# Edge counts in six planes of 4 bits, and one-hot rows of five edge tiles at a time

## The chip, the cores and the metric

The kernel runs on one core of one Trainium2 chip. A core has five engines that work side by side, each through its own instructions in order: TensorE (PE; matmuls into PSUM), VectorE (DVE), ScalarE (ACT), GpSimd (POOL) and SyncE (SP, which here only issues DMAs). They wait for each other through semaphores. The metric is the device time of one execution in microseconds (us). The change is timed against the kernel before.

## The reference

`x` is 1250 nodes by 512 features. It passes a graph attention layer and a small per-row network, each behind a layer norm and with a residual. There are 20,000 edges, sorted by destination, 4 heads of width 512, and every weight is 512 x 512 per head:

```python
q = (x @ Wq + bq).reshape(n, H, OUT_DIM)          # k and v likewise
alpha = einsum('ehc,ehc->eh', q[dst], k[src]) / sqrt(OUT_DIM)
ex = exp(alpha - segment_max(alpha, dst)[dst])
attn = ex / segment_sum(ex, dst)[dst]
agg = segment_sum(attn[:, :, None] * v[src], dst).reshape(n, HC)
x_attn = agg + x @ Wskip + bskip
x_lin = x_attn @ Wlin + blin
h = x_lin + x_attn[:, :OUT_DIM]                   # layer norm with gamma, beta; then x + that
```

The second part (`ffn`) decodes a few columns of each row, runs a tiny network on them and adds to some columns.

## The kernel before

The attention is dense: for each head all 1250 x 1250 scores are made, and each is weighted by the number of edges between the two nodes. So the kernel needs a matrix of edge counts, `count`, 125 destinations by 1250 sources for each of ten windows of destinations (`NT` = 10, `R` = 125).

**Counts.** Since edges are sorted, the edges of one window of destinations lie in about 16 of the 160 edge tiles of 125 edges; with a margin of two on both sides `window(d)` has 20 tiles (18 for the first and the last window), 196 in all. For each tile VectorE makes two one-hot matrices in bf16, one edge per partition: `onehot_src` (125 x 417, line 649) and `onehot_dst` (125 x 125, line 652). TensorE multiplies them (line 1107) and adds up in the PSUM bank `ps_s`. The 1250 sources are folded on 417 columns by weights: a source of the second third counts 256, one of the last third 65536, so each sum holds three counts of 8 bits. ScalarE copies the sums to `packed` as integers (line 485) and writes the four bytes out by four instructions (line 490): three planes of `count`, and the top byte, which only serves to see an overflow. Each leaves a row sum in `planesum`; if the total over all bytes is not 20,000, a slow branch counts again, which this data does not take.

**Products.** Three weight products per head (`p` = 0 to 11: kinds G, M, K) fold the weights into each other. A weight (1 MB) is loaded by SP into one of two buffers `stage` (line 320), split into a high part by ScalarE (`split_hi`, line 477) and a low part by VectorE for even weights (`split_lo`, line 638) or by GpSimd for odd ones (line 389). A product is four chunks (`i`) of twelve matmuls (lines 1023 to 1025). Behind each chunk ScalarE copies the high part (`save_product_hi`, line 506) and VectorE subtracts (`save_product`, line 675, or line 669 or 671 for the kind K); GpSimd stores G and M in DRAM (line 381).

**How the two are woven.** While product `p` runs, the counts of window `p + 1` are made, a quarter behind each chunk. The order is written out by hand. TensorE: chunk `i`, for `i` = 0 some bias rows (`uv_parts`, `bias_rows`), then the counts of part `i` (`count_part`), which wait for the one-hots. VectorE: the one-hots of part `i` (`onehots`, 5 tiles), then `save_product` of chunk `i`, after chunk 1 also `split_lo` of the next product. The one-hots have a ring of 6 tiles. ScalarE: `split_hi` of the next product's odd weight, the copy of chunk 0, the even weight, the copies of chunks 1 to 3, and then `save_counts` of the window just finished. Product 0 is preceded by the counts of window 0 and also makes the layer norm's statistics; between products 1 and 2 the normed `x` is transposed (`xT`, line 761).

**Order of SP's queue.** Two edge loads, the first two weights, the biases `bcol` (line 322), `x` into `acc` (line 323), `blin` spread over 125 partitions into `srow_bc` (line 324), then the weights 2 to 19, each when its buffer has been split. After the last product (`prod_done`) follow `gbuf` and `mbuf`, the first stored products. VectorE waits for `bcol` and `blin` by one semaphore, `bias_in`, before it prepares the bias columns (lines 708 to 711), for which `uv_parts` waits on TensorE.

After the products come ten tiles of the skip product, and then four heads of scores, softmax and outputs; the last part also does the network on rows.

## Time and profile before

| | |
|---|---|
| median of 3 runs | 1200.63 us (1200.16 to 1201.26) |
| profiled execution, first to last instruction (span) | 1199.3 us |
| TensorE busy | 1112.3 us (93%) |
| VectorE busy | 592.5 us (49%) |
| ScalarE busy | 328.9 us (27%) |
| GpSimd busy | 172.5 us (14%) |
| stage of the products and counts | about 0 to 280 us |

Of the profiled execution the page gives only the span; what lies around it is taken as the 1.3 us by which the runs' median is longer. A busy TensorE is not TensorE at its peak: the ends of matmuls are modelled, and short waits are covered by them. So what paces a stage is read from the chain of waits and from the starts of instructions. Durations of neighbouring instructions of one engine overlap by some 0.1 us; the distance of starts is what one costs.

### The profile page before, as it was taken

To read this page: it belongs to the slowest core of one execution; us is meant where nothing else is said; L and a number is where in the kernel's file an instruction comes from. 1 tells how busy PE (TensorE), PEld (TensorE's weight loads), DVE (VectorE), ACT (ScalarE), POOL (GpSimd) and SP (SyncE) were. 2 spreads that over 40 slices of the span, in tenths; PEclk is the share of its full clock that TensorE was granted. 3 is DMA by queue.
4 is the path that set the end of the run, shared out by engine and by line. 5 is a ranking of instruction groups with operands and counts; after the bars stand their busy time and mean duration, and the time that the engine had idled before them with its cause. 6 is when DMAs were issued, how large, how long until landed. Compare 5 with 4: busy or idle time off the path is not lost.

```text
span 1199.3 us, 14798 instructions
## 1 busy us (share of the span) xinstructions
PE 1112.3 (93%) x5666; PEld 896.2 (75%) x5666; DVE 592.5 (49%) x1534; ACT 328.9 (27%) x512; POOL 172.5 (14%) x286
## 2 busy tenths in 40 slices
PE   4599899999999999999999999999999999999971
PEld 2376666677888888888888888888888888887750
DVE  5677888635324333423434332333433235566766
ACT  2164233420122322212223221231322133223220
POOL 2222312230000000000000000000000002543555
PEclk9799899999999999999999999999999999999985
DMA  5442635353001001000100100010010001000101
GB/s 181 145 160 71 193 123 196 120 176 142 1 1 70 1 1 71 1 2 1 71 1 1 70 1 2 1 71 1 1 71 1 1 3 42 11 24 18 35 25 44
DMA packets 13653, 64.41 MB, mean 54 GB/s; under 512 B 1387, under 2 KB 1780, under 8 KB 10001
## 3 DMA queue, kind: packets, MB, share of 16 engines
q1 hardware_dynamic: 8977, 46.67, 11.4%
q0 software_dynamic: 4608, 16.78, 3.7%
q8 instruction: 50, 0.82, 0.3%
q14 instruction: 18, 0.15, 0.0%
HBM read 44.11 MB, written 19.34 MB: 53 GB/s over the span
## 4 chain that ended last, share of the span: by engine, by line
PE 65%; DVE 17%; issue 7%; ACT 5%; POOL 2%; SPq 2%; DMA 2%; POOLq 0%; DVEq 0%; ACTq 0%
PE ps_o L1025 7%; PE ps_o L1023 7%; PE ps_o L1024 7%; PE ps_r L1023 6%; PE ps_r L1024 6%; PE ps_r L1025 6%; PE ps_s L1025 5%; PE ps_s L1024 5%; PE ps_s L1023 5%; DVE onehot_src L649 3%; PE ps_t L1230 3%; SPq L324 2%; DMA stage<-in_Wlin 2%; PE ps_s L1107 1%; DVE opnd_lo L638 1%
## 5 line engine op out<-in xcount | busy, mean ns | idle before, releaser
L1023 PE MATMUL ps_s<-xT_hi,tT 128*125 128x512 f32 (+1 forms) x480 | 175.9, 366 | 0.1
L1024 PE MATMUL ps_s<-xT_lo,tT 128*125 128x512 f32 (+1 forms) x480 | 171.0, 356 | 0.0
L1025 PE MATMUL ps_s<-xT_hi,tT 128*125 128x512 f32 (+1 forms) x480 | 170.9, 356 | 0.0
L1023 PE MATMUL ps_o<-y,pT 125*125 125x512 f32 x400 | 160.3, 401 | 0.0
L1025 PE MATMUL ps_o<-y,pT 125*125 125x512 f32 x400 | 160.0, 400 | 0.0
L1024 PE MATMUL ps_o<-y,pT 125*125 125x512 f32 x400 | 158.7, 397 | 0.0
L603 ACT ACTIVATE prob<-prob,nbias 125x1250 f32<-125x1250 f32 x40 | 53.7, 1342 | 256.1 <-DVE nbias L988 256.1
L980 DVE CUSTOM_DVE_ANT_0 prob<-ps_s,maskb 125x1250 f32<-125x1250 f32 x40 | 58.2, 1456 | 120.0 <-issue 120.0
L558 ACT ACTIVATE pT<-ps_t 125x500 fp32r<-125x500 f32 (+1 forms) x120 | 57.6, 515 | 209.1 <-PE ps_t L1230 209.1
L846 DVE TENSOR_TENSOR pT<-ps_t,pT 125x500 fp32r<-125x500 f32 (+1 forms) x120 | 67.2, 588 | 94.1 <-ACT pT L558 94.1
L420 POOL MEMSET row_mask<- 18x1 f32 x1 | 0.1, 88 | 737.8 <-DMA xz<-in_mlp_w 737.8
L1023 PEld LDWEIGHTS ps_s<-xT_hi,tT 128*125 128x125 f32 x480 | 90.4, 188 | 16.3 <-issue 1.7
L1025 PEld LDWEIGHTS ps_s<-xT_hi,tT 128*125 128x125 f32 x480 | 90.3, 188 | 15.0
L1024 PEld LDWEIGHTS ps_s<-xT_lo,tT 128*125 128x125 f32 x480 | 90.2, 188 | 14.0
L649 DVE TENSOR_SCALAR onehot_src<-node_id,edge_p 125x417 bf16<-125x417 f16 x196 | 99.0, 505 | 1.3 <-PE ps_s L1107 1.3
L1023 PE MATMUL ps_r<-xT_hi,gbuf 128*128 128x250 f32 x320 | 90.1, 282 | 1.0 <-issue 0.9
L1024 PE MATMUL ps_r<-xT_lo,gbuf 128*128 128x250 f32 x320 | 89.5, 280 | 0.0
L1025 PEld LDWEIGHTS ps_o<-y,pT 125*125 125x125 f32 x400 | 74.9, 187 | 19.4
L1025 PE MATMUL ps_r<-xT_hi,gbuf 128*128 128x250 f32 x320 | 89.2, 279 | 0.0
L1024 PEld LDWEIGHTS ps_o<-y,pT 125*125 125x125 f32 x400 | 75.4, 188 | 18.0
L1023 PEld LDWEIGHTS ps_o<-y,pT 125*125 125x125 f32 x400 | 75.1, 188 | 17.9 <-issue 0.9
L1107 PE MATMUL ps_s<-onehot_src,onehot_dst 125*125 125x417 bf16 x196 | 58.0, 387 | 25.2 <-DVE onehot_dst L652 22.0
(237 smaller groups left out, 1989.0 us busy)
## 6 DMA issues: line engine op xcount, KB each, us to landing
products<-prod_parts POOLq DMA_DIRECT2D x32, 512.0 KB, 3.6
gbuf<-products SPq DMA_DIRECT2D x4, 2048.0 KB, 7.7
mbuf<-products SPq DMA_DIRECT2D x4, 2048.0 KB, 7.9
stage<-in_Wq SPq DMA_DIRECT2D x4, 1024.0 KB, 7.5
stage<-in_Wk SPq DMA_DIRECT2D x4, 1024.0 KB, 5.8
stage<-in_Wv SPq DMA_DIRECT2D x4, 1024.0 KB, 4.8
stage<-in_Wlin SPq DMA_DIRECT2D x4, 1024.0 KB, 6.0
stage<-in_Wskip SPq DMA_DIRECT2D x4, 1024.0 KB, 5.8
```

What stands on the lines that cost most here:

```text
L324: sp.dma_start(srow_bc[0:R, :], blin.partition_broadcast(R)).then_inc(bias_in, 16)
L558: nc.scalar.activation(pT[d % 2][0:R, 0, a:a + w, :], ps_t[0:R, (3 * d + j) % 2, 0:w * R].rearrange("p (k r) -> p k r", k=w), ACT.Copy).th ...
L603: nc.scalar.activation(prob[d % 2][0:R, :], prob[d % 2][0:R, :], ACT.Exp, scale=SCALE, bias=nbias[0:R, d:d + 1]).then_inc(exp_done, 1)
L638: nc.vector.tensor_tensor(opnd[n % 4][1][:], stage[0][:], opnd[n % 4][0][:].bitcast(F32), ALU.subtract).then_inc(split_ready[0], 1)
L649: nc.vector.tensor_scalar(onehot_src[i % RING][0:R, 0:NP], node_id[0:R, 0:NP], edge_p[0:R, 0, t:t + 1], edge_p[0:R, 1, t:t + 1], ALU.is_eq ...
L846: nc.vector.tensor_tensor(pT[d % 2][0:R, 1, a:a + w, :], ps_t[0:R, (3 * d + j) % 2, 0:w * R].rearrange("p (k r) -> p k r", k=w), pT[d % 2] ...
L980: nc.vector.tensor_tensor_reduce(prob[d % 2][0:R, :], ps_s[0:R, 0:N], maskb[0:R, :], 1.0, -0.1 * MASKED, ALU.subtract, ALU.max, top[0:R, d ...
L1023: nc.tensor.matmul(out_, a[0], b[0], start=start, stop=False)
L1024: nc.tensor.matmul(out_, a[0], b[1], start=False, stop=False)
L1025: return nc.tensor.matmul(out_, a[1], b[0], start=False, stop=stop)
L1107: nc.tensor.matmul(ps_s[0:R, 0:NP], onehot_dst[n % RING][0:R, :], onehot_src[n % RING][0:R, 0:NP], start=(t == window(d)[0]), stop=(t == w ...
L1230: ins = nc.tensor.transpose(ps_t[0:R, (3 * d + j) % 2, R * k:R * k + R], prob[d % 2][0:R, R * (a + k):R * (a + k) + R], ident[0:R, 0:R])
```

## The change

Counts are held in six planes of 4 bits: the sources are folded on 209 columns with weights 1, 16, 256 and so on, so `onehot_src` is 125 x 209 per tile and a count matmul has 209 columns. The one-hots of a whole part (4 or 5 tiles) are made by three VectorE instructions that take two tensors each, with repeated operands: compare for the destinations (now 128 wide), compare for the sources, and a multiplication of the destinations by the edge's weight, which now sits on that side. The ring holds three such parts. The sums are taken apart on two engines: ScalarE packs (`pack_counts`), VectorE makes the even and the odd digits by two instructions (`digits`), and ScalarE writes three planes by one instruction each time and sums the top byte (`save_counts`), now between the copies of chunks 0 and 1 of the next product. The preparation of the edge numbers is rewritten. The load of `blin` stands behind the last product, with a semaphore of its own (`blin_in`), since its buffer now overlays one that the products use.

```diff
-RING = 6
+RING = 3
+BATCH = 5
-PLANES = 3
+PLANES = 6
+SUMS = 3
@@ sync
-                    sp.dma_start(srow_bc[0:R, :], blin.partition_broadcast(R)).then_inc(bias_in, 16)
             sp.wait_ge(prod_done, 12 * H)
+            sp.dma_start(srow_bc[0:R, :], blin.partition_broadcast(R)).then_inc(blin_in, 16)
@@ scalar
+            def pack_counts(d):
+                act.wait_ge(onehot_used, parts_before(d + 1))
+                if d:
+                    act.wait_ge(nibbles_ready, d)
+                    act.wait_ge(count_saved, SUMS * d)
+                nc.scalar.activation(packed[0:R, :], ps_s[0:R, 0:NP], ACT.Copy).then_inc(packed_ready, 1)
             def save_counts(d):
-                nc.scalar.activation(packed[0:R, 0:NP], ps_s[0:R, 0:NP], ACT.Copy).then_inc(packed_ready, 1)
-                act.wait_ge(packed_ready, d + 1)
-                planes = packed[0:R, 0:NP].bitcast(U8).rearrange("p (n b) -> p b n", b=4)
-                for b in range(PLANES + 1):
-                    to = count[0:R, d, NP * b:NP * b + NP] if b < PLANES else onehot_src[0][0:R, NP + 1:2 * NP + 1]
-                    nc.scalar.activation(to, planes[:, b, :], ACT.Copy,
-                                         accum_out=planesum[0:R, d, b:b + 1]).then_inc(count_saved, 1)
+                act.wait_ge(nibbles_ready, d + 1)
+                planes = count[0:R, d, :].rearrange("p (b two n) -> p two b n", two=2, n=NP)
+                for half in range(2):
+                    digits = nibble[half][0:R, :].bitcast(U8).rearrange("p (n b) -> p b n", b=4)
+                    nc.scalar.activation(planes[:, half], digits[:, 0:PLANES // 2, :], ACT.Copy,
+                                         accum_out=planesum[0:R, d, half:half + 1]).then_inc(count_saved, 1)
...
             for p in range(3 * H):
                 for i in range(KC):
+                    if i == 1 and p < NT:
+                        save_counts(p)
...
                 if p + 1 < NT:
-                    save_counts(p + 1)
+                    pack_counts(p + 1)
@@ vector
-            def onehots(d, some):
-                for t in some:
-                    i = made[0]
-                    if i >= RING:
-                        dve.wait_ge(onehot_used, i - RING + 1)
-                    nc.vector.tensor_scalar(onehot_src[i % RING][0:R, 0:NP], node_id[0:R, 0:NP],
-                                            edge_p[0:R, 0, t:t + 1], edge_p[0:R, 1, t:t + 1],
-                                            ALU.is_equal, ALU.mult)
-                    nc.vector.tensor_scalar(onehot_dst[i % RING][0:R, :], node_id[0:R, R * d:R * d + R],
-                                            edge_f[0:R, 1, t:t + 1], None, ALU.is_equal).then_inc(onehot_ready, 1)
-                    made[0] += 1
+            def onehots(d, i):
...
+                if made[0] >= RING:
+                    dve.wait_ge(onehot_used, made[0] - RING + 1)
...
+                nc.vector.tensor_tensor(onehot_dst[b][0:R, 0:n, :],
+                                        node_id[0:R, R * d:R * d + P].unsqueeze(1).broadcast_to([R, n, P]),
+                                        edge_h[0:R, 1, t0:t0 + n].unsqueeze(2).broadcast_to([R, n, P]),
+                                        ALU.is_equal).then_inc(dve_step, 1)
+                nc.vector.tensor_tensor(onehot_src[0:R, b, 0:n, :],
+                                        node_id[0:R, 0:NP].unsqueeze(1).broadcast_to([R, n, NP]),
+                                        edge_h[0:R, 0, t0:t0 + n].unsqueeze(2).broadcast_to([R, n, NP]),
+                                        ALU.is_equal)
+                dve.wait_ge(dve_step, steps[0])
+                nc.vector.tensor_tensor(onehot_dst[b][0:R, 0:n, :], onehot_dst[b][0:R, 0:n, :],
+                                        weight[0:R, t0:t0 + n].unsqueeze(2).broadcast_to([R, n, P]),
+                                        ALU.mult).then_inc(onehot_ready, 1)
+            def digits(d):
+                dve.wait_ge(packed_ready, d + 1)
+                if d:
+                    dve.wait_ge(count_saved, SUMS * d)
+                nc.vector.tensor_scalar(nibble[0][0:R, :], packed[0:R, :], NIBBLES, None, ALU.bitwise_and)
+                nc.vector.tensor_scalar(nibble[1][0:R, :], packed[0:R, :], 4, NIBBLES, ALU.logical_shift_right,
+                                        ALU.bitwise_and).then_inc(nibbles_ready, 1)
@@ tensor
-                for t in part(d, i):
-                    n = used[0]
-                    pe.wait_ge(onehot_ready, n + 1)
-                    nc.tensor.matmul(ps_s[0:R, 0:NP], onehot_dst[n % RING][0:R, :], onehot_src[n % RING][0:R, 0:NP],
+                pe.wait_ge(onehot_ready, used[0] + 1)
...
+                for j, t in enumerate(part(d, i)):
+                    ins = nc.tensor.matmul(ps_s[:, 0:NP], onehot_dst[b][0:R, j, :], onehot_src[0:R, b, j, :],
```

VectorE where product 3 begins, before: the subtraction of the last chunk of product 2, the five one-hot pairs of window 4's first part, and the subtraction of product 3's first chunk (`prod_parts<-ps_t`).

```order
L669 COPY acc<-ps_r 128x512
L649 TENSOR_SCALAR onehot_src_93<-node_id,edge_p 125x417
L652 TENSOR_SCALAR onehot_dst_99<-node_id,edge_f 125x125
L649 TENSOR_SCALAR onehot_src_94<-node_id,edge_p 125x417
L652 TENSOR_SCALAR onehot_dst_100<-node_id,edge_f 125x125
L649 TENSOR_SCALAR onehot_src_95<-node_id,edge_p 125x417
L652 TENSOR_SCALAR onehot_dst_101<-node_id,edge_f 125x125
L649 TENSOR_SCALAR onehot_src_96<-node_id,edge_p 125x417
L652 TENSOR_SCALAR onehot_dst_102<-node_id,edge_f 125x125
L649 TENSOR_SCALAR onehot_src_97<-node_id,edge_p 125x417
L652 TENSOR_SCALAR onehot_dst_103<-node_id,edge_f 125x125
L675 TENSOR_TENSOR prod_parts<-ps_t,prod_parts 128x512
```

The same place on VectorE in the changed kernel (line 715 is the former 669, line 721 the former 675):

```order
L715 COPY acc<-ps_r 128x512
L698 TENSOR_SCALAR nibble_104<-packed 125x209
L699 TENSOR_SCALAR nibble_105<-packed 125x209
L680 TENSOR_TENSOR onehot_dst_95<-node_id,edge_h 125x640
L684 TENSOR_TENSOR onehot_src<-node_id,edge_h 125x1045
L689 TENSOR_TENSOR onehot_dst_95<-onehot_dst_95,weight 125x640
L721 TENSOR_TENSOR prod_parts<-ps_t,prod_parts 128x512
```

Ten one-hot instructions have become three, and the two digit instructions of window 3 stand in front of them.

ScalarE where product 4 begins, before: the copy of product 3's last chunk (`prod_parts<-ps_r`), the counts of window 4, the odd weight's split (`opnd_hi<-stage_91`), and the copies of product 4's chunks.

```order
L506 ACTIVATE prod_parts<-ps_r 128x512
L485 ACTIVATE packed<-ps_s 125x417
L490 ACTIVATE count,planesum<-packed 125x417 x3
L490 ACTIVATE onehot_src_93,planesum<-packed 125x417
L477 ACTIVATE opnd_hi<-stage_91 128x2048
L506 ACTIVATE prod_parts<-ps_t 128x512 x2
L506 ACTIVATE prod_parts<-ps_o 128x512
```

The same place on ScalarE in the changed kernel:

```order
L531 ACTIVATE prod_parts<-ps_r 128x512
L504 ACTIVATE packed<-ps_s 125x209
L496 ACTIVATE opnd_hi<-stage_91 128x2048
L531 ACTIVATE prod_parts<-ps_t 128x512
L512 ACTIVATE count,planesum<-nibble_104 125x3x209
L512 ACTIVATE count,planesum<-nibble_105 125x3x209
L515 ACTIVATE spill,planesum<-packed 125x209
L531 ACTIVATE prod_parts<-ps_t 128x512
```

Of the counting only the packing still stands in front of the weight's split, behind which GpSimd's line 389 (now 408) starts; the rest has moved behind the copy of chunk 0.

## Rows read from the trace of the kernel before

**Rows 1.** The page's chain that ended last: shares of the span by engine.

```profile
PE 65%; DVE 17%; issue 7%; ACT 5%; POOL 2%; SPq 2%; DMA 2%; POOLq 0%; DVEq 0%; ACTq 0%
```

**Rows 2.** The chain of waits by line, 60 to 290 us.

```profile
by line: DVE onehot_src L649 13.5%; PE ps_s L1107 6.9%; DVE opnd_lo L638 5.7%; PE ps_t L1023 5.5%; PE ps_r L1025 5.4%; PE ps_r L1023 5.3%; PE ps_r L1024 5.3%; PE ps_t L1025 5.2%; PE ps_t L1024 5.2%; issue 4.5%; DVE onehot_dst L652 3.9%; PE 
```

**Rows 3.** Busy time by windows: engines' us, granted clock, DMA share, GB/s.

```profile
120.00:150.00 30.00, 26.11 (x99) 18.16 (x98) 25.27 (x66) 7.82 (x16) 11.32 (x8) 0.89 0.60 195
```

**Rows 4.** Groups by line, 0 to 420 us: busy us, mean ns | idle before.

```profile
L649 DVE TENSOR_SCALAR onehot_src<-node_id,edge_p 125x417 bf16<-125x417 f16 x196 | 99.0, 505 | 1.3 <-PE ps_s L1107 1.3
L1107 PE MATMUL ps_s<-onehot_src,onehot_dst 125*125 125x417 bf16 x196 | 58.0, 387 | 25.2 <-DVE onehot_dst L652 22.0
L652 DVE TENSOR_SCALAR onehot_dst<-node_id,edge_f 125x125 bf16<-125x125 f16 x196 | 54.0, 275 | 0.0
...
L490 ACT ACTIVATE count<-packed 125x417 uint16<-125x417 uint8 x30 | 16.2, 543 | 0.3
```

**Rows 5.** The chain of waits, 195 to 210 us: start us, us, what.

```profile
199.23 0.89 PE ps_s L1107 x5
...
202.89 0.61 ACT prod_parts L506
...
204.28 2.20 DVE opnd_lo L638
...
207.88 0.30 DVE onehot_src L649
208.18 0.16 DVE onehot_dst L652
```

**Rows 6.** Timeline of TensorE, first matmuls of chunks: start us, us, what.

```profile
108.64 0.52 PE L1023 MATMUL ps_r<-opnd_hi 128*128 128x512 f32 x1
...
199.80 0.55 PE L1023 MATMUL ps_t<-opnd_hi 128*128 128x512 f32 x1
...
203.43 0.55 PE L1023 MATMUL ps_o<-opnd_hi 128*128 128x512 f32 x1
...
228.18 0.54 PE L1023 MATMUL ps_r<-opnd_hi 128*128 128x512 f32 x1
```

**Rows 7.** Timeline of GpSimd and VectorE in product 4.

```profile
138.94 4.53 POOL L389 TENSOR_TENSOR opnd_lo<-stage,opnd_hi 128x2048 fp32r<-128x2048 f32 x1 [3.20 <-ACT opnd_hi L477]
...
140.05 3.56 DVE L649 TENSOR_SCALAR onehot_src<-node_id,edge_p 125x417 bf16<-125x417 f16 x1
```

**Rows 8.** Timeline of GpSimd and VectorE near the end.

```profile
1153.58 1.29 POOL L452 TENSOR_TENSOR acc<-xz,acc 125x512 f32<-125x512 f32 x1
1153.60 1.35 DVE L897 SCALAR_TENSOR_TENSOR ones<-xz,bits_w 125x64 f32<-125x64 f32 x1
```

**Rows 9.** The chain of waits, 60 to 290 us.

```profile
71.78 0.84 PE ps_t L1046 x8
...
86.63 5.96 DVE xT_lo L761 x10
```

**Rows 10.** Timeline of SP's queue at the start.

```profile
3.32 19.39 SPq L324 DMA_DIRECT2D srow_bc<-in_blin  x1
22.76 1.89 SPq L320 DMA_DIRECT2D stage<-in_Wv  x1
```

**Rows 11.** The chain of waits, 0 to 70 us.

```profile
24.70 18.15 DMA stage<-in_Wlin
```

**Rows 12.** Windows of 1 us; the last three columns: granted clock, DMA share, GB/s.

```profile
16.00:17.00 1.00, 0.00 (x0) 0.00 (x0) 1.00 (x1) 0.00 (x0) 1.00 (x1) 1.00 0.33 127
...
28.00:29.00 1.00, 0.00 (x0) 0.00 (x0) 0.00 (x0) 0.00 (x0) 0.00 (x0) 1.00 1.06 231
```

**Rows 13.** TensorE's waits, 0 to 290 us: us, times, longest.

```profile
PE ps_s L1068 <- DVE bsum L711: 14.5, 1, 14.5
```

**Rows 14.** Timeline of VectorE at the start.

```profile
4.50 0.52 DVE L684 TENSOR_SCALAR plane<-edge_f 125x160 f32<-125x160 f32 x2
```

**Rows 15.** The tile of blin: ns min/median/max, first and last start us.

```profile
L787 DVE TENSOR_TENSOR srow_bc<-ps_r,srow_bc x1: 680/680/680, 280.0 to 280.0; 125x512 f32<-125x512 f32 x1
```

More of the change, by code:

```diff
@@ L102, in graph_layer @@
         xT = [put(f"xT_{s}", [P, KC, N], F32R) for s in ("hi", "lo")]
-        count = put("count", [P, NT, PLANES * NP + 1], U16)
+        count = put("count", [P, NT, PLANES * NP], U16)
         acc = put("acc", [P, NT, D], F32)
@@ L141, in graph_layer @@
         prod = [prod_parts[:, s] for s in range(2)]
-        onehot_src = [put(f"onehot_src{i}", [P, N if i == 0 else NP + 1], BF16) for i in range(RING)]
-        onehot_dst = [put(f"onehot_dst{i}", [P, R], BF16) for i in range(RING)]
-        node_id = put("node_id", [P, N], F16)
+        onehot_src = put("onehot_src", [P, RING, BATCH, NP], BF16)
+        onehot_dst = [put(f"onehot_dst{i}", [P, BATCH, P], BF16) for i in range(RING)]
+        node_id = put("node_id", [P, N + P - R + 1], F16)
         edge_i = put("edge_i", [P, 2, ET], I32)
         edge_f = put("edge_f", [P, 2, ET], F32)
-        edge_p = put("edge_p", [P, 2, ET], F32)
-        plane = [put(f"plane{i}", [P, ET], F32) for i in range(2)]
-        packed = put("packed", [P, NP + 1], I32)
+        at_plane = put("at_plane", [P, ET], F32)
+        edge_h = put("edge_h", [P, 2, ET], F16)
+        weight = put("weight", [P, ET], BF16)
+        packed = put("packed", [P, NP], I32)
+        nibble = [put(f"nibble{i}", [P, NP], I32) for i in range(2)]
+        spill = put("spill", [P, NP], BF16)
         bcol = put("bcol", [P, 4, H * KC], F32)
@@ L680, in _ @@
             link(nc.vector.tensor_copy(edge_f[0:R], edge_i[0:R]))
-            source = edge_f[0:R, 0, :]
-            for i in range(2):
-                link(nc.vector.tensor_scalar(plane[i][0:R, :], source, float(NP * (i + 1)), None, ALU.is_ge))
-            link(nc.vector.scalar_tensor_tensor(out=edge_p[0:R, 0, :], in0=plane[0][0:R, :], scalar=-float(NP),
-                                                in1=source, op0=ALU.mult, op1=ALU.add))
-            link(nc.vector.scalar_tensor_tensor(out=edge_p[0:R, 0, :], in0=plane[1][0:R, :], scalar=-float(NP),
-                                                in1=edge_p[0:R, 0, :], op0=ALU.mult, op1=ALU.add))
-            link(nc.vector.tensor_scalar(edge_p[0:R, 1, :], plane[0][0:R, :], 255.0, 1.0, ALU.mult, ALU.add))
-            link(nc.vector.scalar_tensor_tensor(out=edge_p[0:R, 1, :], in0=plane[1][0:R, :], scalar=65280.0,
-                                                in1=edge_p[0:R, 1, :], op0=ALU.mult, op1=ALU.add))
-            dve.wait_ge(ids_ready, 1)
-            half = len(window(0)) // 2
-            onehots(0, window(0)[0:half])
+            source, place = edge_f[0:R, 0, :], at_plane[0:R, :]
+            link(nc.vector.tensor_scalar(place, source, -float(NP // 2), 1.0 / NP, ALU.add, ALU.mult))
+            link(nc.vector.tensor_scalar(place, place, ROUND, None, ALU.add))
+            link(nc.vector.tensor_scalar(place, place, ROUND, None, ALU.subtract))
+            nc.vector.scalar_tensor_tensor(out=edge_h[0:R, 0, :], in0=place, scalar=-float(NP), in1=source,
+                                           op0=ALU.mult, op1=ALU.add)
+            nc.vector.tensor_copy(edge_h[0:R, 1, :], edge_f[0:R, 1, :])
+            link(nc.vector.tensor_scalar(weight_i[0:R, :], place, 4 * 2.0 ** 23, ONE_BITS, ALU.mult, ALU.add))
+            link(nc.vector.tensor_copy(weight[0:R, :], weight_i[0:R, :].bitcast(F32)))
+            dve.wait_ge(ids_ready, 1)
+            for i in range(2):
+                onehots(0, i)
             split_lo(0)
-            onehots(0, window(0)[half:])
-            dve.wait_ge(bias_in, 32)
+            for i in range(2, KC):
+                onehots(0, i)
+            dve.wait_ge(bias_in, 16)
             dve.wait_ge(pool_step, 6)
@@ L729, in _ @@
                 for i in range(KC):
+                    if i == 0 and p < NT:
+                        digits(p)
                     if p + 1 < NT:
-                        onehots(p + 1, part(p + 1, i))
+                        onehots(p + 1, i)
                     save_product(p, [i])
@@ L1175, in step @@
                         for c, w in COLS:
[L1176 to L1177 removed]
+                            ins = nc.tensor.matmul(ps_s[0:R, c:c + w], onehot_dst[0][0:R, 0, 0:R],
+                                                   again_src[0:R, c:c + w], start=start, stop=stop)
                         ins.then_inc(again_used, 1)
```

58 lines of the change are left out of this document (37 added, 21 removed).

## The prediction

> **What bounds the kernel now.** I read the page's chain of waits first. TensorE carries 65% of it, VectorE 17%, and the one-hot rows of line 649 are the largest VectorE entry [rows 1]. The change touches only the first 280 us, so the second view is the chain of 60 to 290 us by line: there the one-hot builds are the largest item of all, 13.5% (line 649) plus 3.9% (line 652) of 230 us, some 40 us, and the count matmuls that eat them 6.9%, 16 us [rows 2]. This is where the reader is to look: in the products stage VectorE and TensorE pace each other, chunk by chunk.
>
> The loop of one chunk is read from the chain between 195 and 210 us [rows 5] and from chunk starts in the timeline [rows 6]. TensorE: 5 counts (0.89 us) and 12 matmuls of a product chunk; chunk starts 199.80 and 203.43 lie 3.63 us apart, so the chunk itself is 2.74. VectorE: when the chunk is done (202.87) ScalarE copies it, VectorE subtracts, and 1.4 us after the chunk's end it is free (204.28); then it builds the next five one-hot pairs at 0.30 + 0.16 = 0.46 us each, 2.33 us. So the counts of the next chunk can start 1.4 + 2.33 = 3.73 us after the last chunk's end, and TensorE asks for them after 3.63. The two are level. What comes on top is late in full: the subtraction of a weight (line 638, 2.20 us, once in most products) [rows 5], and a stall: while GpSimd's subtraction of line 389 runs (138.94, 4.53 us), a one-hot of 0.4 us takes 3.56 [rows 7].
>
> **Term 1, the one-hot rows.** Removed: 196 pairs, 196 x 0.465 = 91 us on VectorE without the stalls (the rows' sums, 99.0 and 54.0, hold these and overlaps [rows 4]). Added: 40 batches (four per window, ten windows) of three two-input instructions, for five tiles 640, 1045 and 640 elements. The trace has no two-input instruction on 16-bit data. Its 4-byte ones give two points: ten of 500 elements in 5.96 us, 0.596 each [rows 9], and 2048 elements in 2.20 us [rows 5]. Slope 1.04 ns per element, 0.08 us fixed. A batch is then 2325 x 1.04 ns + 3 x 0.08 = 2.65 us, against 2.33 for five pairs. Bounds: at 0.52 ns per element, half the slope, 1.43 us (the 16-bit one-hots of now, 417 elements in 0.30 us [rows 5], show that 16-bit data with one input is faster than that slope); with twice the fixed part 2.9 us. I take 2.65, the nearest rows in kind of instruction.
>
> The Trainium skill, Vector Engine (DVE) Microarchitecture Reference, section 5.1, speaks against this change: two results per cycle want every operand stepping by one in its innermost dimension, and a single element read again and again in a two-source 16-bit operation was measured at one per cycle. All three instructions here read one operand that way. By it a batch is 2.65 us, as by the slope; no run so far shows it.
>
> **Term 2, the counts.** 196 matmuls of 417 columns become 196 of 209. Now five take 0.89 us, 0.178 each [rows 5]. For small ones the nearest row is eight of 128 columns in 0.84 us, 0.105 each [rows 9]; I take 0.10, 0.5 us for five; bounds 0.09 (half of now) and 0.178 (the weight load decides). TensorE's loop falls from 3.63 to 3.23 us.
>
> Both terms together: batch ready 1.4 + 2.65 = 4.05 us after a chunk's end, wanted after 3.23. TensorE then waits in every other chunk (a late batch gives VectorE a head start on the next), two chunks take 4.05 + 3.23 = 7.28 us, now 2 x 3.63 = 7.26. What TensorE saves, it waits.
>
> **Term 3, the digits.** Two one-input instructions on 209 integers stand before the first batch of a product. Two of 160 elements take 0.52 us [rows 14]; with the overlap I take 0.45 (bounds 0.2 and 0.6), on the path once a product. They wait for ScalarE's packing, a new wait with the whole next batch queued behind it; but ScalarE packs right behind the copy of the last chunk, while VectorE subtracts that chunk, so the wait is over when VectorE comes to it.
>
> **Term 4, the stall.** ScalarE now does four conversions between packing and the weight copy that releases GpSimd, 4 x 0.54 = 2.2 us [rows 4]; the change puts them behind it. So line 389 starts 2.2 us earlier, and falls into the first batch instead of behind the first subtraction. Do two-input instructions stall there too? Yes: at 1153.58 GpSimd reads SBUF for 1.29 us, and a VectorE instruction on 64 elements with two SBUF inputs takes 1.35 [rows 8]. The stall becomes 4.5 us, in front of the first counts.
>
> **The sum.** Products without line 389 and with line 638: (4.05 + 0.45) + 3.23 + (4.05 + 2.2) + 3.23 = 17.2 us. With both: 9.0 + 3.23 + 6.25 + 3.23 = 21.7. With line 389 alone: 9.0 + 3.23 + 4.05 + 3.23 = 19.5. Of the products 3 to 8 (from 0) four have both, one (4) line 389 alone, one (7) line 638 alone: 4 x 21.7 + 19.5 + 17.2 = 123.5. In the trace they take from 108.64 to 228.18, 119.5 us [rows 6]. That holds a cold stretch: the mean granted clock between 120 and 150 us is 0.89 [rows 3], so 6.6 us were spent at 1.2 instead of 2.4 GHz, behind the wait of product 4, and cost up to 3.3 us. The wait there grows to 9.0 - 3.23 = 5.8 us, so the cost stays; 2 us of it I count (the rest falls where TensorE waits anyway; bounds 0 and 3.3). 125.5 - 119.5 = +6.0, 1.0 a product; the products 1 and 2 at the same rate +2.0, product 0 +1.0.
>
> **Term 5, blin.** Its load is accepted by SP after 19.39 us, when x is nearly through, and lands with VectorE waiting, and TensorE behind it for 14.5 us [rows 10, 13]. That wait goes. Late next is Wlin: it lands 42.85 (24.70 + 18.15) [rows 11], and ScalarE's split of it stands ahead of the first product's copy, VectorE's next batch behind that. So the gain is only how much earlier Wlin lands. With x alone a third of the 16 DMA engines move 127 GB/s [rows 12], and blin is 125 rows like x: 256 KB, 2.0 us. I take -2.0. Bounds: 0, if another transfer fills the gap; -7, if Wv and Wlin start when their buffers are free (from 13 us) and x's 2.56 MB, then a third of their 2.1 MB, run through at 127 GB/s from about 9 us on (to 35).
>
> At nothing: blin's late load (needed by line 787 at 280.0 [rows 15], issued when the last product ends near 275; without that cover up to 2 us on VectorE, while TensorE has two tiles of work; gbuf and mbuf stand behind it on SP, and TensorE wants gbuf only after the ten skip tiles); the longer preparation and the weight split that falls behind GpSimd at the start (some 2 us, under the wait for Wlin); ScalarE's conversions (1.8 us instead of 2.2, behind the split); GpSimd's wider table.
>
> +6.0 + 2.0 + 1.0 - 2.0 = +7.0. On the profiled span 1199.3 that is 1206.3; the median of the runs, 1200.63, lies 1.3 above the span, so **1207.6 us**.
>
> **Rivals.** *Two elements per cycle*: the other side, not slower. If the batches run at 0.52 ns, 1.43 us, the batch is ready after 2.83 and TensorE paces at 3.23. The three kinds of product become 14.8, 19.3 and 17.5: 109.5 + 2 in place of 119.5, -8.0 for six, -4.0 for the other three, -2.0 for blin: 1186.6. It decides when a batch falls below 1.8 us (3.23 - 1.4). For it: 16-bit one-input rows beat the slope. Against: no two-input row does. 0.17. The Trainium skill, VectorE: DVE Perf Modes, section on the perf-mode tier table, gives 16-bit tensor_tensor from SBUF this double rate; the trace has no such instruction.
>
> *The start gains more*: Wlin at 35 to 38 us and digits at 0.2 us. For it: between 28 and 29 us all 16 engines are busy and move only 231 GB/s [rows 12], so something there is slower than need be. Against: Wlin's part stays behind x on the same third of the engines in any order. The loop's +9 less 2 for the digits (nine products, 0.25 less each) less 6 for the landing: about 1201.5. 0.13.
>
> *The counts get no cheaper*: if the weight load keeps a count at 0.178, TensorE's loop stays 3.63 while the batch is late: two chunks 7.68, +0.4 twice a product, eight products: 1214. For it: a weight load of 125 columns stays in front of every count. Against: the eight of 128 columns at 0.105 have one too [rows 9]. 0.12.
>
> The forecast, 1201 to 1217 by its own bounds, has 0.58. The **range** 1185 to 1217 takes in the start, the counts and the upper part of the double rate. A measurement of this kernel tells about 0.2% (2.4 us) from no change. Faster by more: 0.17 + half of the 0.13 + 0.03 of the forecast = 0.27; within: 0.13; slower: 0.60.
>
> **What would show it.** Right: a batch instruction on 1045 elements near 1.15 us, batches 2.65 us apart from stalls; count starts 0.10 us apart; TensorE waiting for the batch in every other chunk and 5 to 6 us once in the products with line 389; Wlin landing near 40.8; products 3 to 8 some 125 us. Wrong: a 1045-element instruction near 0.6 us, a stall that doesn't touch the batch, or counts at 0.178.

## The result, and the profile after

The changed kernel takes 1220.44 us (four runs, 1217.46 to 1223.56), the kernel before 1200.39: ratio 1.0161, 95% interval 1.0147 to 1.0176. It is slower by 20 us, where the forecast was +7 and its range ended at 1217. The profiled execution has a span of 1215.4 us; it is the shortest of the four, so the trace shows 16.1 of the 20 us. The runs stand in the order of their mean granted clock: spans 1215.4, 1217.0, 1219.9 and 1221.5 us go with clocks of 0.964, 0.962, 0.958 and 0.956 (before: 1199.3 at 0.968). Before any row of a stage is read, that says where to look.

The page's chain by engine, then the chain of 60 to 290 us by line: VectorE's share grows from 17% [rows 1] to 19%, and the three lines of a batch hold 28% of 230 us, 65 us; before, two lines held 40 [rows 2].

```profile
PE 62%; DVE 19%; issue 7%; ACT 5%; POOL 3%; DMA 2%; POOLq 0%; DVEq 0%; SPq 0%; ACTq 0%
```

```profile
by line: DVE onehot_dst L689 14.9%; DVE onehot_src L684 6.7%; DVE opnd_lo L665 6.7%; DVE onehot_dst L680 6.6%; PE ps_t L1072 5.4%; PE ps_r L1072 5.3%; PE ps_s L1157 5.3%; PE ps_t L1073 5.2%; PE ps_r L1073 5.2%; PE ps_t L1074 5.1%; PE ps_r L
```

The groups by line, 0 to 420 us (busy us, mean ns, then the idle time before them), for [rows 4]: the counts halve, 58.0 to 29.0 us, but TensorE's idle time in front of them goes from 25.2 to 71.9. GpSimd's subtraction has a mean of 5.57 us; in the kernel before its ten took 4.53 to 4.63.

```profile
L408 POOL TENSOR_TENSOR opnd_lo<-stage,opnd_hi 128x2048 fp32r<-128x2048 f32 x10 | 55.6, 5565 | 87.4 <-ACT opnd_hi L496 87.3
L689 DVE TENSOR_TENSOR onehot_dst<-onehot_dst,weight 125x640 bf16<-125x640 bf16 (+1 forms) x40 | 54.0, 1351 | 0.0
L684 DVE TENSOR_TENSOR onehot_src<-node_id,edge_h 125x1045 bf16<-125x1045 f16 (+1 forms) x40 | 48.8, 1220 | 0.0
...
L680 DVE TENSOR_TENSOR onehot_dst<-node_id,edge_h 125x640 bf16<-125x640 f16 (+1 forms) x40 | 37.9, 947 | 0.0
...
L1157 PE MATMUL ps_s<-onehot_src,onehot_dst 125*128 125x209 bf16 x196 | 29.0, 286 | 71.9 <-DVE onehot_dst L689 71.9
```

Windows of 30 us (engines' busy us, granted clock, DMA share, GB/s), for [rows 3]: TensorE is busy for 19.7 of 30 us, before 26.1, and the mean clock is 0.85 and 0.87, before 0.89 and 0.94.

```profile
120.00:150.00 30.00, 19.73 (x84) 13.39 (x83) 25.18 (x21) 10.38 (x20) 12.44 (x6) 0.85 0.38 140
150.00:180.00 30.00, 25.36 (x110) 18.74 (x110) 24.04 (x25) 7.40 (x12) 8.06 (x5) 0.87 0.29 106
```

One batch and what follows it, from VectorE's and TensorE's timeline (start us, us), for [rows 5, 6]. Start to start, the three instructions take 0.73, 1.16 and 0.74 us, 2.63 in all; the five counts hold the next chunk back by 0.41 us (182.47 to 182.88), and one chunk with its counts is 3.25 us (182.88 to 186.13).

```profile
179.70 0.82 DVE L680 TENSOR_TENSOR onehot_dst<-node_id,edge_h 125x640 bf16<-125x640 f16 x1
180.43 1.25 DVE L684 TENSOR_TENSOR onehot_src<-node_id,edge_h 125x1045 bf16<-125x1045 f16 x1
181.59 0.82 DVE L689 TENSOR_TENSOR onehot_dst<-onehot_dst,weight 125x640 bf16<-125x640 bf16 x1
182.33 0.69 DVE L717 TENSOR_TENSOR acc<-ps_o,acc 128x512 f32<-128x512 f32 x1
...
182.47 0.64 PE L1157 MATMUL ps_s<-onehot_src,onehot_dst 125*128 125x209 bf16 x5 [2.38 <-DVE onehot_dst L689]
...
182.88 0.47 PE L1072 MATMUL ps_r<-opnd_hi 128*128 128x512 f32 x1
...
186.13 0.48 PE L1072 MATMUL ps_t<-opnd_hi 128*128 128x512 f32 x1
```

Product 4, timelines of GpSimd, VectorE and TensorE, for [rows 7]: GpSimd's subtraction starts inside the batch, the batch's last instruction takes 5.13 us, TensorE waits 5.62, and its next matmuls take 0.78 and 0.63 us, where those of a full-clock chunk take 0.39: that is the lower of TensorE's two clock levels, 1.2 in place of 2.4 GHz. From 150.75 the chunk takes 4.82 us instead of 3.0; below, a chunk with such matmuls is called slow.

```profile
143.92 5.27 POOL L408 TENSOR_TENSOR opnd_lo<-stage,opnd_hi 128x2048 fp32r<-128x2048 f32 x1 [0.35 <-ACT opnd_hi L496]
...
144.75 5.13 DVE L689 TENSOR_TENSOR onehot_dst<-onehot_dst,weight 125x640 bf16<-125x640 bf16 x1
...
150.02 1.03 PE L1157 MATMUL ps_s<-onehot_src,onehot_dst 125*128 125x209 bf16 x5 [5.62 <-DVE onehot_dst L689]
...
150.75 0.78 PE L1072 MATMUL ps_t<-opnd_hi 128*128 128x512 f32 x1
...
152.17 0.63 PE L1072 MATMUL ps_t<-opnd_hi 128*128 128x512 f32 x1
```

Where the 16.1 us lie, by first matmuls of chunks. Product 1 starts 2.3 us earlier (61.27; before 63.55). From there to the last chunk of product 2 it is 51.5 us (before 45.1): +6.4. From there to the last chunk of product 8 it is 131.0 us (before 119.5): +11.5. The rest adds 0.5.

```profile
61.27 0.48 PE L1072 MATMUL ps_t<-opnd_hi 128*128 128x512 f32 x1
...
112.80 0.47 PE L1072 MATMUL ps_r<-opnd_hi 128*128 128x512 f32 x1
...
243.82 0.48 PE L1072 MATMUL ps_r<-opnd_hi 128*128 128x512 f32 x1
```

Over products 3 to 8 the mean granted clock (third number from the right) falls from 0.96 to 0.91, the first line before, the second after. The kernel before has two slow chunks there (5.00 us from 145.92 and 4.67 from 166.54, a full-clock one 3.05), the changed one five (5.45, 4.82, 4.13, 4.27 and 4.58 us, a full-clock one 3.0).

```profile
108.64:228.18 119.54, 111.01 (x464) 76.92 (x464) 99.74 (x266) 43.80 (x80) 33.73 (x21) 0.96 0.45 157
```

```profile
112.80:243.82 131.02, 101.28 (x465) 73.26 (x463) 112.00 (x114) 39.98 (x68) 36.74 (x21) 0.91 0.39 142
```

SP's queue at the start and Wlin's transfer, for [rows 10, 11]: Wv's load is taken up at 13.41 instead of 22.76, Wlin's at 22.55 instead of 24.70, and Wlin lands at 40.08 instead of 42.85.

```profile
13.41 8.58 SPq L339 DMA_DIRECT2D stage<-in_Wv  x1
```

```profile
22.55 17.53 DMA stage<-in_Wlin
```

### The profile page after: what moved, and what is told of

Its sections match the earlier page's. It is cut to its first block, busy times and chain, and to the rows that moved or that the text cites. A ratio compares the mean times of both kernels' runs of the same rounds, so it can differ in the third digit from the quotient of the medians.

```text
span 1215.4 us, 14536 instructions
## 1 busy us (share of the span) xinstructions
PE 1091.0 (90%) x5666; PEld 888.5 (73%) x5666; DVE 613.5 (50%) x1283; ACT 322.3 (27%) x492; POOL 184.2 (15%) x286
## 4 chain that ended last, share of the span: by engine, by line
PE 62%; DVE 19%; issue 7%; ACT 5%; POOL 3%; DMA 2%; POOLq 0%; DVEq 0%; SPq 0%; ACTq 0%
PE ps_o L1074 7%; PE ps_o L1072 7%; PE ps_o L1073 7%; PE ps_r L1072 6%; PE ps_r L1073 6%; PE ps_r L1074 6%; PE ps_s L1074 5%; PE ps_s L1073 5%; PE ps_s L1072 5%; DVE onehot_dst L689 3%; PE ps_t L1279 3%; DVE onehot_dst L680 2%; DVE opnd_lo L665 1%; DMA stage<-in_Wlin 1%; DVE onehot_src L684 1%
## 5 line engine op out<-in xcount | busy, mean ns | idle before, releaser
L1157 PE MATMUL ps_s<-onehot_src,onehot_dst 125*128 125x209 bf16 x196 | 29.0, 286 | 71.9 <-DVE onehot_dst L689 71.9
L1157 PEld LDWEIGHTS ps_s<-onehot_src,onehot_dst 125*128 125x128 bf16 x196 | 17.2, 107 | 87.1 <-DVE onehot_dst L689 60.8
```

The lines of the kernel that those rows point to most:

```text
L1157: ins = nc.tensor.matmul(ps_s[:, 0:NP], onehot_dst[b][0:R, j, :], onehot_src[0:R, b, j, :], start=(t == window(d)[0]), stop=(t == window(d ...
```

## The experiments

Times are medians; a ratio is to the kernel before on the same chip, with its 95% interval. Theory A holds that the two-input batch is what costs: by its length, by the stalls it takes part in, and by the colder clock behind the waits.

**One-input rows.** The diff is shortened.

```diff
-                nc.vector.tensor_tensor(onehot_dst[b][0:R, 0:n, :], <node ids>, <edge_h step 0>, ALU.is_equal)
-                nc.vector.tensor_tensor(onehot_src[0:R, b, 0:n, :], <node ids>, <edge_h step 0>, ALU.is_equal)
-                nc.vector.tensor_tensor(onehot_dst[b][0:R, 0:n, :], ..., <weight step 0>, ALU.mult)
+                for j, t in enumerate(tiles):
+                    nc.vector.tensor_scalar(onehot_src[0:R, b, j, :], node_id[0:R, 0:NP], edge_q[0:R, t:t + 1], None, ALU.is_equal)
+                    nc.vector.tensor_scalar(onehot_dst[b][0:R, j, :], ..., edge_f[0:R, 1, t:t + 1], weight_f[0:R, t:t + 1], ALU.is_equal, ALU.mult)
```

> The changed kernel, with its one-hot rows built again by instructions with one input tensor, two for each edge tile (209 and 128 elements, the weight multiplied in by the second one), still five tiles to a batch, six planes and counts of 209 columns. Theory A (the batch of two-input instructions, 2.63 us, is what costs; everything else in the change is worth little or is a gain): a batch is 5 x (0.19 + 0.16) = 1.75 us, ready 1.4 + 1.75 = 3.15 us after a chunk's end, TensorE asks after 3.25, so it waits only at the stalls and behind the long subtraction: 1188 to 1196, below the kernel before. Rival B (planes, digits and ScalarE's order cost as much): it stays above 1208. Rival C (the stall in the first batch decides, whatever the batch): 1205 to 1215, waits of 4 to 6 us after the first chunk remain.

1203.10 us, ratio 1.0005 (0.9996 to 1.0015): all of the loss is gone, but nothing is gained. Product 1 to the end of product 2 falls from 51.5 to 46.0 us, products 3 to 8 from 131.0 to 120.3. A pair is 0.40 us, not the 0.35 expected (timeline of VectorE): five are 2.0 us.

```profile
160.45 0.26 DVE L680 TENSOR_SCALAR onehot_src<-node_id,edge_q 125x209 bf16<-125x209 f16 x1
160.63 0.30 DVE L682 TENSOR_SCALAR onehot_dst<-node_id,edge_f,edge_i 125x128 bf16<-125x128 f16 x1
160.85 0.27 DVE L680 TENSOR_SCALAR onehot_src<-node_id,edge_q 125x209 bf16<-125x209 f16 x1
```

The two-input instructions carry the loss. No range was hit: A had 1188 to 1196, B above 1208, C 1205 to 1215. Rivals B and C fall as the whole of it; waits of 5.1 and 3.2 us under GpSimd's subtraction stay, as C had them, with slow chunks behind them (4.48 and 4.59 us), so the time stops level with the kernel before and not 6 us or more under it.

**GpSimd's subtraction cut, in both kernels.**

```diff
+                        c = slice(0, D if n < 4 else 32)
-                        nc.gpsimd.tensor_tensor(opnd[n % 4][1][:], stage[1][:], ...
+                        nc.gpsimd.tensor_tensor(opnd[n % 4][1][:, :, c], stage[1][:, :, c], ...
```

> The changed kernel with most of GpSimd's weight subtraction left out from the third odd weight on (32 of 512 columns in each quarter are subtracted; the rest keeps old values, so products and output are not the reference's). Read it beside the kernel before with the same cut. Theory A (batch length plus stall, and the colder clock that both bring): the first batch loses its 4 to 5 us stall in the products with that subtraction, the waits after the first chunk fall to 1 us, the chunks behind them run at full clock: 16 us less than the changed kernel, about 1204, and 10 to 15 us above the kernel before with the same cut. Rival C (the stall is all of it): the two cut kernels are level. Rival D (the batch is all of it): the cut is worth the same in both kernels, the difference stays 20 us.

> The kernel before with the same cut of GpSimd's weight subtraction (most of it left out, output not the reference's). Theory A: the late one-hots after the second chunk (waits of 3.2, 1.2 and 1.3 us and cold chunks of 5.0 and 4.7 us) go: 1188 to 1192. Rival C: much the same, since in both the stall is all that differs; then the changed kernel with this cut lands within 3 us of it. Rival D: 1195 or more.

Changed kernel: 1201.05 us (1196.34 to 1209.65). Kernel before: 1190.15, ratio 0.9907 (0.9889 to 0.9924). The subtraction costs the changed kernel some 20 us and the kernel before 12; some 10 us between the two remain without it, so neither C nor D is the whole. The spread of the first is itself a finding: its spans run from 1194.3 us at a clock of 0.968 to 1207.6 at 0.956.

**Fillers in TensorE's waits.**

```diff
+FILL = {(3, 2): 20, (4, 0): 40, (5, 0): 28, (5, 2): 16, (6, 2): 14, (7, 0): 8, (7, 2): 20, (8, 0): 24, (8, 2): 12}
...
+                    for _ in range(FILL.get((p, i), 0)):
+                        nc.tensor.matmul(wbank[i + 1][:, 0:256], left[0][:, 0, cols], right[0][:, 0, 0:256], start=True, stop=True)
                     if p + 1 < NT:
                         count_part(p + 1, i)
```

> The changed kernel with filler matmuls of 256 columns put in front of nine of TensorE's waits for a batch (8 to 40 of them in products 3 to 8, about as long as the wait there), into the bank that the next chunk overwrites. Nothing is left out. Theory A (of the +11.5 us of products 3 to 8, some 8 us are chunks at 1.2 GHz behind these waits): the clock stays at 1.00 through the products, the chunks behind the waits take 3.0 us: 1211 to 1215. Rival (the clock costs nothing, since the late chunk only hides other waits): 1220. Rival (fillers make the waits longer than they save): 1222 or more.

1210.36 us, ratio 1.0068 (1.0051 to 1.0084), against 1.0161 and 1.0169 without: 10 us come back though not one instruction of work is less. Over products 3 to 8 the granted clock is 1.00; in product 4 the fillers (143.27 in the timeline) stand where the 5.62 us wait was, and the matmul behind them takes 0.47 us.

```profile
114.60:236.33 121.73, 113.42 (x648) 89.51 (x645) 112.25 (x114) 40.02 (x68) 36.99 (x21) 1.00 0.42 154
```

```profile
114.60 0.48 PE L1074 MATMUL ps_r<-opnd_hi 128*128 128x512 f32 x1
...
143.27 4.95 PE L1109 MATMUL ps_t<-opnd_hi 128*128 128x256 f32 x40
...
149.19 0.62 PE L1164 MATMUL ps_s<-onehot_src,onehot_dst 125*128 125x209 bf16 x5 [0.96 <-DVE onehot_dst L691]
149.58 0.47 PE L1074 MATMUL ps_t<-opnd_hi 128*128 128x512 f32 x1
...
236.33 0.47 PE L1074 MATMUL ps_r<-opnd_hi 128*128 128x512 f32 x1
```

Products 3 to 8 take 236.33 - 114.60 = 121.7 us instead of 131.0: the colder clock costs the changed kernel 9.3 us there. Not all of that is loss against the kernel before, whose two slow chunks are 1.95 and 1.6 us longer than a full-clock one. No run put fillers into that kernel; by these lengths it loses at most 3.6 us to the clock, and of the 11.5 us between the two kernels some 6 to 9 are the clock and the rest is waits.

**The changed kernel again.** No edit.

> The changed kernel once more, unaltered, beside the variants that go with it. Clock theory: its runs spread over some 6 us again, each longer by the time that its mean granted clock is lower, and the profile shows other chunks slow than the first one did (five of 4.1 to 5.5 us there), with the same waits. Rival (the waits themselves vary): the clock is alike in all runs and the sum of TensorE's waits for batches (44 us from 50 to 262 us) differs instead.

1221.46 us (1215.38 to 1225.30), ratio 1.0169 (1.0143 to 1.0195); spans 1213.3, 1218.1, 1220.9, 1223.2 us at clocks 0.964, 0.959, 0.958, 0.955. TensorE's waits in products 3 to 8 are those of the first trace to 0.1 us (3.1, 5.6, 3.8, 2.4, 2.0, 3.0, 3.4), and the slow chunks fall behind the same five of them, which was not expected. In product 1 both differ: the slow chunk stands behind a wait of 4.55 us in the first trace, behind one of 1.93 us here. Both traced runs have a mean clock of 0.964. So it is not shown that the waits are the same in a run at 0.955; that the clock and not the waits makes the spread rests on the spans and the clocks, which stand in the same order in all eight runs.

**ScalarE's order.**

```diff
-                    if i == 1 and p < NT:
+                    if i == 0 and p < NT:
                         save_counts(p)
                     if i == 0 and p + 1 < 3 * H:
                         split_hi(p + 1, 1)
```

> The changed kernel with ScalarE's three conversions of the counts put back in front of the weight copies, where the kernel before has its conversions. Theory A (the new order lets GpSimd's subtraction start 2 us earlier, into the first batch, and in product 1 it puts the conversions between a 3.0 us wait for the layer norm's factors and the copy of the second chunk): the stall goes behind the first batch, product 1 loses its 4.5 us wait before the last chunk: 3 to 8 us less than the changed kernel, 1212 to 1217. Rival (a stall costs the same wherever it falls, and the copy of the first chunk is now late by 2 us): 1220 to 1224.

1212.98 us (1206.55 to 1217.14), ratio 1.0073 (1.0049 to 1.0096): 8 us of the loss by the medians hang on where the conversions stand. In product 4 GpSimd now starts behind the first batch, and the stall falls into the second one:

```profile
145.28 4.55 POOL L408 TENSOR_TENSOR opnd_lo<-stage,opnd_hi 128x2048 fp32r<-128x2048 f32 x1 [3.18 <-ACT opnd_hi L496]
```

```profile
146.38 4.13 DVE L680 TENSOR_TENSOR onehot_dst<-node_id,edge_h 125x640 bf16<-125x640 f16 x1
```

Product 1 hardly gains: its start to the end of product 2 takes 51.0 us in this trace and 50.2 in the one of the changed kernel again. That part of the expectation failed. Products 3 to 8 take 127.6 us in this trace (240.51 - 112.93) for 131.0; it is the longest of the seven runs.

What these runs give back (20 us by the one-input rows, 19 without the subtraction, 10 by the fillers, 8 by the order) overlaps, for the first alone is the whole loss: they are not shares of one sum.

**blin alone, in the kernel before.**

```diff
-                    sp.dma_start(srow_bc[0:R, :], blin.partition_broadcast(R)).then_inc(bias_in, 16)
...
+            sp.wait_ge(prod_done, 12 * H)
+            sp.dma_start(srow_bc[0:R, :], blin.partition_broadcast(R)).then_inc(blin_in, 16)
```

> The kernel before with blin's load alone moved behind the products, on a semaphore of its own; all else is as before. Theory (Term 5): Wlin lands 2 to 3 us earlier (39.9 to 40.9 instead of 42.85), product 1 starts by as much earlier, all later products keep the lead: 1.5 to 3 us less than the kernel before, ratio 0.9975 to 0.999. Rival 1 (another wait takes it up within the products): 0. Rival 2 (the load is late at the end and VectorE waits there): 0 to 2 us more. Rival 3 (the gain at the start is larger, since in the kernel before TensorE waits 14.5 us for VectorE's bias sums behind this load): 5 us less or more.

1198.15 us, ratio 0.9968 (0.9955 to 0.9981): -3.5 us, a little more than the theory's 1.5 to 3. SP takes up Wv's load at 12.88, and Wlin lands at 39.7:

```profile
12.88 8.59 SPq L321 DMA_DIRECT2D stage<-in_Wv  x1
```

```profile
21.51 18.17 DMA stage<-in_Wlin
```

**A probe of VectorE's forms.** One run. Five added instructions, each twice; the second round, from the timeline (in the first, one of them met GpSimd's subtraction).

> The changed kernel with five extra VectorE instructions, each twice, while VectorE waits at the start; their results go to a buffer that is overwritten later. On 1045 16-bit elements: (1) the change's own form, one operand repeated element by element, the other row repeated; (2) one operand a row repeated, the other plain; (3) both plain (1044 elements); (4) one input tensor and a scalar; and (5) as 4 on 209 elements. Theory A (the repeated element alone holds the rate at one element per cycle): 1 takes 1.16 us, 2 and 3 take 0.62. Rival (any two-input instruction of this kind runs at one per cycle): 1, 2 and 3 all 1.16 us. Both expect 0.62 for 4 and 0.19 for 5.

```profile
25.75 1.25 DVE L747 TENSOR_TENSOR count<-node_id,edge_h 125x1045 bf16<-125x1045 f16 x1
27.04 0.71 DVE L750 TENSOR_TENSOR count<-node_id 125x1045 bf16<-125x1045 f16 x1
27.78 0.70 DVE L753 TENSOR_TENSOR count<-node_id 125x1044 bf16<-125x1044 f16 x1
28.52 0.50 DVE L754 TENSOR_SCALAR count<-node_id,edge_f 125x1045 bf16<-125x1045 f16 x1
29.06 0.28 DVE L755 TENSOR_SCALAR count<-node_id,edge_f 125x209 bf16<-125x209 f16 x1
```

The operand whose elements are each repeated costs the factor: 1.25 against 0.71 us; a repeated row costs nothing measurable (0.71, 0.70). Theory A holds. The one-input form is faster still than expected: (0.50 - 0.28) / 836 = 0.26 ns per element.

**Towards a better kernel.** Four runs, put together from the findings: one-input rows with ScalarE's order; then product 0's copies ahead of the next weights' splits (diff); then GpSimd's subtraction on VectorE; and the kernel before with blin late and the same start.

```diff
-                    if i == 0 and p + 1 < 3 * H:
+                    if i == 0 and 0 < p < 3 * H - 1:
                         split_hi(p + 1, 1)
                     save_product_hi(p, i)
...
+                    if i == KC - 1 and p == 0:
+                        split_hi(p + 1, 1)
+                        split_hi(p + 1, 0)
...
```

In the changed kernel ScalarE waits 20.46 us for Wlin, ahead of product 0's copies:

```profile
40.11 1.91 ACT L496 ACTIVATE opnd_hi<-stage 128x2048 fp32r<-128x2048 f32 x1 [20.46 <-DMA stage<-in_Wlin]
```

> Rows by instructions with one input tensor (as in the first experiment) and ScalarE's conversions back in front of the weight copies (as in the order experiment), the rest as in the changed kernel. Theory A (both causes are separate: batches of 2.05 instead of 2.63 us, and a stall that falls behind the first batch): some 5 to 8 us below the one-input kernel alone (1203.1), 1195 to 1198, and below the kernel before. Rival (with the shorter batch the stall costs the same in either place, and the order no longer matters): 1202 to 1204.

1198.24 us, ratio 0.9969 (0.9955 to 0.9982).

> The same, and in product 0 ScalarE copies the four finished chunks before it splits the next product's weights (it waited until 40 us for Wlin ahead of the first copy), and VectorE takes the layer norm's sums and its own split behind the fourth chunk. Theory: TensorE no longer waits 14 us for the third batch; product 1 starts when Wlin is split, 40 + 1.9 + 4.5 = 46.5 us, instead of 61: with later work in product 1 (the layer norm's factors come after that) 8 to 13 us below the run without it, 1183 to 1189. Rival (the layer norm chain takes it back in product 1): 1193 or more.

1187.98 us, ratio 0.9890 (0.9872 to 0.9908). Product 1 starts at 48.94 us, behind the split:

```profile
48.94 0.79 PE L1067 MATMUL ps_t<-opnd_hi 128*128 128x512 f32 x1 [9.99 <-DVE opnd_lo L668]
```

> The same as the last, and VectorE does the odd weights' subtraction itself behind the third chunk (2.28 us), so that GpSimd's 4.5 us one, and the stall of VectorE under it, are gone. Theory (a stall costs VectorE 4.5 us where the work itself costs it 2.3): 3 to 8 us below the last. Rival (the wait moves to the fourth chunk, 2.2 us each, with as many cold chunks behind it): within 2 us of the last.

1188.32 us, ratio 0.9880 (0.9861 to 0.9900): no gain over the last; the rival was right, waits of 2.5 us with slow chunks behind them (4.1 to 4.6 us) stand in the place of the stall.

> The kernel before, its three planes and its one-hot rows pair by pair, with two things of the last runs only: blin's load behind the products, and in product 0 ScalarE's copies ahead of the next weights' splits (VectorE's layer norm sums and split behind the fourth chunk). It tells what the six planes are worth once the rows are built by one-input instructions. Theory A (planes and counts of 209 columns are worth next to nothing, since VectorE sets the pace in both; the start is worth 10 us in any kernel): 1186 to 1191, level with the six-plane kernel with the same start (1187.98). Rival (the six planes gain and the start does the rest): 1193 or more.

1190.70 us, ratio 0.9921 (0.9904 to 0.9937). The early start is what beats both kernels, in either: 5.6 us by the ratios and 7.5 by the medians on top of blin here, 10 in the six-plane one, which is the fastest, level with the one whose subtraction is on VectorE, at 13 to 14 us under the kernel before. Six planes with one-input rows may be worth 3 us of that; the two intervals overlap by a little.

## Why the prediction was wrong

The direction was right and the size was not: +20 us for +7. By its steps:

- **Term 1, right.** The batch takes 2.63 us for 2.65, at (1.25 - 0.82) / 405 = 1.06 ns per element. The rival of two elements per cycle is out for these instructions; the probe shows two-input rows without a repeated element near the time that it asked for (0.70 us for 1044 elements). The Trainium skill, Vector Engine (DVE) Microarchitecture Reference, section 5.1, has a two-source 16-bit operation that reads one element again and again at one element per cycle; the probe agrees: 1.25 us with it, 0.70 without.
- **Term 2, right.** The counts start 0.08 us apart, TensorE's loop is 3.25 us for 3.23. The rival of dear counts is out. TensorE does wait in every other chunk (2.0, 1.3 and 3.0 us at 202.42, 211.98 and 221.67, nothing at 207.27 and 215.21).
- **Term 3, right in size.** Two digits take 186.78 to 187.14, 0.36 us for 0.45.
- **Term 4, right in place.** The stall falls into the first batch of product 4 and takes 4.4 us for 4.5 (an instruction of 0.74 us takes 5.13), and TensorE waits 5.62 for the 5.8 worked out. The order experiment shows what that place costs.
- **The sum of the waits, a little high.** With the clock held up by fillers, products 3 to 8 take 121.7 us; the three kinds of product had given 123.5.
- **The clock, the step that failed.** The prediction said "The wait there grows to 9.0 - 3.23 = 5.8 us, so the cost stays; 2 us of it I count". It took the cold stretch of the kernel before for a fixed cost that stays, and read only one of two (the second slow chunk, from 166.54, lies outside its window of 120 to 150 us). The changed kernel has five slow chunks in these products, behind waits of 2.0 to 5.6 us; they cost 9.3 us in the trace, by the fillers, where 2 were counted. That is 7.3 of the 9.1 us by which the trace missed. The runs at a lower clock (0.956 for 0.964) are up to 6 us longer, so the median lies 5 us above the traced span instead of 1.3; about 2 us of these lie between a run's own span and its time.
- **Products 1 and 2, mis-sized:** +2.0 "at the same rate", +6.4 measured. This was a mechanism left out: GpSimd waits for VectorE too. Here GpSimd's smallest instruction lasts until a batch of VectorE ends (66.96 us); in the kernel before (first line) it does not. Timelines of GpSimd, VectorE, ScalarE and TensorE in product 1:

```profile
67.09 0.33 POOL L401 TENSOR_SCALAR veps<-mv 125x10 f32<-125x10 f32 x1 [1.70 <-DVE mv L756]
```

```profile
64.10 3.00 POOL L420 TENSOR_SCALAR veps<-mv 125x10 f32<-125x10 f32 x1 [1.71 <-DVE mv L804]
...
64.25 0.82 DVE L680 TENSOR_TENSOR onehot_dst<-node_id,edge_h 125x640 bf16<-125x640 f16 x1
64.98 1.24 DVE L684 TENSOR_TENSOR onehot_src<-node_id,edge_h 125x1045 bf16<-125x1045 f16 x1
66.14 0.82 DVE L689 TENSOR_TENSOR onehot_dst<-onehot_dst,weight 125x640 bf16<-125x640 bf16 x1
...
70.66 1.52 ACT L549 ACTIVATE acc<-acc,nmr,rstd 125x512 f32<-125x512 f32 x2 [3.05 <-POOL nmr L423]
...
80.12 1.06 PE L1157 MATMUL ps_s<-onehot_src,onehot_dst 125*128 125x209 bf16 x5 [4.55 <-DVE onehot_dst L689]
```

  The first of the layer norm's factors takes 3.00 us, in the kernel before 0.33, with one-input rows 0.47. ScalarE waits 3.05 us for the last one (before 0.40), then come the conversions and only then the copy of chunk 1, and TensorE waits 4.55 us for the last batch. With one-input rows the two products are back at 46.0 us. Of the 6.4 us, 4.7 lie in product 1 (33.8 us to the first matmul of product 2, at 95.10; before 29.2, to 92.72) and 1.8 in product 2. The slow chunk behind the wait takes 4.89 us for 3.90, so 1.0 us of the 6.4 is the clock. The place of the conversions alone is not the cause, since the order run took them away and gained under 1 us. How the rest divides between GpSimd's delay and the batches' own length was not tried and stays open.
- **Term 5, right in kind, somewhat low.** blin alone is worth 3.5 us for 2.0; Wlin lands at 40.08 for 40.8, which rules out the rival of an earlier start (35 to 38). That VectorE needs the late load at the end was costed at nothing; it waits 1.3 us for it at 296.6, and the tail adds 0.5 us in all.

The trace's miss adds up: clock +7.3, waits of products 3 to 8 -1.8, products 1 and 2 +4.4, the start -1.3 (-2.3 for -1.0), the tail +0.5, in all +9.1 on the +7.0. The durations of the terms were near; the answer was off because waits were priced at their own length, and because GpSimd's wait for VectorE was left out. A range worked out from the bounds of durations could not hold that.

## What to carry to other kernels

Price a new wait of TensorE twice: its length, and the chunk behind it at the lower clock, if the trace of before shows slow matmuls behind waits of that size; fillers in the wait tell in one run how much of a loss is clock. One instruction for many small ones gains nothing if it has a second tensor input whose elements are each repeated: five pairs of small one-input instructions (2.0 us) beat the three large ones (2.63). And look at what an in-order engine waits for first: ScalarE's 20 us wait for a weight, ahead of copies that were ready, was worth 10 us in the six-plane kernel, where the six planes themselves may be worth 3.

## What the runs showed of the hardware

- GpSimd and VectorE shut each other out in both directions when VectorE has two inputs in SBUF: 0.33 becomes 3.00 us on GpSimd's side, 0.74 becomes 5.13 on VectorE's. At the start GpSimd's 4.5 us subtraction lasts 10.47 us and ends 4.4 us after VectorE's last batch (18.15), and VectorE's next instruction, 0.18 us elsewhere, then takes 4.50. The Trainium skill, SBUF — State Buffer, section "Who interferes with whom", says that whichever of the two begins first keeps the shared ports for its whole instruction; these rows agree. Whose turn comes next varies: at the start six instructions of VectorE go before the waiting GpSimd, in product 4 GpSimd gets in between the second and the third instruction of a batch, though the trace shows no gap there; why stays open. One-input rows are stalled as well (3.56 us in [rows 7], 4.51 on a row of 128 elements in the first experiment), but they don't hold GpSimd up: its subtraction takes 4.53 to 4.63 us in the kernel before.

```profile
12.06 10.47 POOL L408 TENSOR_TENSOR opnd_lo<-stage,opnd_hi 128x2048 fp32r<-128x2048 f32 x1 [7.88 <-ACT opnd_hi L496]
```

```profile
17.33 0.82 DVE L689 TENSOR_TENSOR onehot_dst<-onehot_dst,weight 125x640 bf16<-125x640 bf16 x1
18.07 4.50 DVE L754 CAST bpad<-bcol 128x16 fp32r<-128x16 f32 x1
```

- One-input 16-bit rows fit 0.26 ns per element plus 0.13 us with one scalar (209 elements 0.18 us, 125 elements 0.16 [rows 5]) and plus 0.19 with two (417 elements 0.30 [rows 5], 128 elements 0.22): a second scalar, with the operation that uses it, costs 0.06 us, more than the 128 elements (0.03).
- A kernel's own spread goes with the granted clock: with blin alone moved, where TensorE waits 7.3 us for one-hot rows between 50 and 262 us, eight spans lie within 1195.4 to 1197.1 us at 0.969 and 0.970; the changed kernel, where it waits 42.5 and 40.0 us, has 1213.3 to 1223.2 in two sets of four, at 0.964 to 0.955. The sum of the waits alone does not tell the spread: with the subtraction cut, 28.1 us of waits go with spans from 1194.3 to 1207.6.
